# A gated scan and a binary feed-forward layer on one core: the head rebuilt, with w_norm moved from x into W_in

## The chip, the cores and the metric

The kernel runs on one core of one Trainium2 chip. The metric is the device time of the core in microseconds (us), as the median of repeated executions.

## The reference, cut to what matters

```python
# x: (8, 256, 128); W_in: (512, 128); W_dt: (256, 256); W_out: (128, 256)
h   = x * rsqrt(mean(x * x, axis=-1) + 1e-5) * w_norm
uv  = einsum('bkd,ed->bke', h, W_in)
u, z = silu(uv[..., :256]), uv[..., 256:]
lam = sigmoid(einsum('bki,ji->bkj', u, W_dt) + b_dt)
s_t = lam_t * s_(t-1) + (1 - lam_t) * u_t          # scan over k
y   = einsum('bki,di->bkd', s * silu(z), W_out)
x1  = layernorm(x + (x + y))
f   = gelu(einsum('bsd,hd->bsh', x1, bw1) + b1)    # bw = mean|w| * sign(w), H = 512
out = layernorm(x1 + einsum('bsh,dh->bsd', f, bw2) + b2)
```

## The kernel before

The 2048 rows of x are worked through in four blocks (g = 0 to 3) of 512 rows, two sequences each; a block is four tiles of 128 rows by 128 columns. Every engine has its own list of instructions, written out by hand in the order in which they are to run, and the engines are tied by semaphores. An engine that waits holds up all that stands behind it in its list.

For a block, VectorE sums the squares of the rows (`mean_squares`; for block 2 it is ScalarE), GpSimd raises them to the power -1/2 (`inverse_rms`), VectorE multiplies the rows by that (`scale_rows`, for block 3 ScalarE), and TensorE turns the four tiles (`turn_x`, for block 0 in two halves, `turn_x_first`). The turned block stands in PSUM with d on the partitions. ScalarE copies it as float32r to `hT_hi`, multiplied by w_norm, which is one number for each partition (`norm_weight`, `norm_weight_first`); VectorE makes the rest, turned block times w_norm minus `hT_hi`, as `hT_lo` (`norm_weight_low`, `norm_weight_low_first`). Both write with a stride, so that time is contiguous (`in_time`). W_in is split into `win_hi` (ScalarE) and `win_lo` (VectorE) in the same way, once. A chunk of 128 columns of u or z is then win_lo by hT_hi, win_hi by hT_hi and win_hi by hT_lo, added up in one of four PSUM banks (`high_products` and `low_product`; in block 0 the high ones by halves of 256 columns). ScalarE takes each chunk out by Silu, TensorE forms the gate, VectorE scans, and the output product, the first layernorm, the feed-forward layer and the second layernorm follow.

At the start SyncE issues all loads, one after the other on its queue: block 0 of x in two halves, W_in, w_norm, the blocks 1 and 2, W_dt, block 3, b_dt and the rest. ScalarE loads its table for Silu. TensorE waits for the identity that GpSimd makes and then transposes it 16 times into a bank that nobody reads (`WARM`), until the scaled rows come.

The order of VectorE in the head (L911 to L923) is: squares of block 0 in two halves, `scale_rows(0)` in two halves, `win_low`, squares of block 1, a wait for w_norm, both halves of the low part of block 0, `scale_rows(1)`, squares of block 3, `scale_rows(2)`, the low part of block 1.

Of the kernel before, what the change touches and what calls it, by code (L numbers as in the profile page):

```python
# [5 lines left out]
ALU = mybir.AluOpType  # L6
ACT = mybir.ActivationFunctionType
AX_X = mybir.AxisListType.X
F32 = mybir.dt.float32
F32R = mybir.dt.float32r  # L10

P = 128
# [4 lines left out]
def gated_scan_then_binary_ffn(nc, x, w_norm, W_inT, W_dtT, b_dt, W_outT, w1, w1T, b1, w2, w2T, b2, out):  # L17
# [11 lines left out]
    J = GT // P  # L29
# [31 lines left out]
    JH = J // 2  # L61
# [9 lines left out]
    WARM = 16  # L71
# [8 lines left out]
    def in_time(hT, half=None):  # L80

        tiles = hT.rearrange("d (p j) -> d j p", j=J)
        return tiles if half is None else tiles[:, half * JH:(half + 1) * JH]

    with ExitStack() as ctx:
        def sb(name, shape, dt=F32):
            return ctx.enter_context(nc.sbuf_tensor(name, shape, dt))
# [4 lines left out]
        def sem(name):  # L92
            return ctx.enter_context(nc.semaphore(name))


        wnorm_sb = sb("wnorm_sb", [P, 1])
        win_sb = sb("win_sb", [P, 2 * INNER])
        win_hi = sb("win_hi", [P, 2 * INNER], F32R)
        win_lo = sb("win_lo", [P, 2 * INNER], F32R)
# [22 lines left out]
        ones = sb("ones", [P, P])  # L122
        minus_half = sb("minus_half", [P, J])
# [50 lines left out]
        zeroed = sem("zeroed")  # L174
        ident_ready = sem("ident_ready")
# [59 lines left out]
        def _(sp):  # L235
# [6 lines left out]
            sp.dma_start(win_sb[:], W_inT).then_inc(win_in, 16)  # L242
            sp.dma_start(wnorm_sb[:], w_norm).then_inc(wnorm_in, 16)
# [4 lines left out]
            sp.dma_start(bdt_sb[:], b_dt).then_inc(bdt_in, 16)  # L248
# [104 lines left out]
        def _(act):  # L353
            def norm_weight(g):

                act.wait_ge(xT_ready, g + 1)
                if g >= 2:
                    act.wait_ge(chunk_ready, read_last("uz", g - 2))
                nc.scalar.activation(in_time(hT_hi[:, g % 2]), turn[:].rearrange("d (j p) -> d j p", j=J),
                                     ACT.Copy, scale=wnorm_sb[:, 0:1]).then_inc(hThi_ready, 1)  # L360

            def norm_weight_first(half):

                act.wait_ge([xT_first_ready, xT_ready][half], 1)
                nc.scalar.activation(in_time(hT_hi[:, 0], half), turn_first[half].rearrange("d (j p) -> d j p", j=JH),  # L365
                                     ACT.Copy, scale=wnorm_sb[:, 0:1]).then_inc([hThi_first_ready, hThi_ready][half], 1)
# [79 lines left out]

            nc.scalar.preload_act_table(ACT.Silu)
            act.wait_ge(win_in, 16)
            nc.scalar.activation(win_hi[:], win_sb[:], ACT.Copy).then_inc(winhi_ready, 1)
            act.wait_ge(wnorm_in, 16)  # L450
            norm_weight_first(0)
            norm_weight_first(1)
# [4 lines left out]
            norm_weight(1)  # L457
# [6 lines left out]
            norm_weight(2)  # L464
# [13 lines left out]
            norm_weight(3)  # L478
# [44 lines left out]
        def _(pe):  # L523
# [139 lines left out]

            pe.wait_ge(ident_ready, 1)
            for i in range(WARM):
                nc.tensor.transpose(wide[0][:, 0:P], ident[:], ident[:])  # L666
# [57 lines left out]
        def _(dve):  # L724
# [9 lines left out]

            def win_low():
                dve.wait_ge(win_in, 16)
                dve.wait_ge(winhi_ready, 1)
                nc.vector.tensor_tensor(win_lo[:], win_sb[:], win_hi[:].bitcast(F32),
                                        ALU.subtract).then_inc(winlo_ready, 1)
# [9 lines left out]
            def norm_weight_low(g):  # L749

                dve.wait_ge(hThi_ready, g + 1)
                if g >= 2:
                    dve.wait_ge(chunk_ready, read_last("uz", g - 2))
                nc.vector.scalar_tensor_tensor(out=in_time(hT_lo[:, g % 2]),  # L754
                                               in0=turn[:].rearrange("d (j p) -> d j p", j=J),
                                               scalar=wnorm_sb[:, 0:1], in1=in_time(hT_hi[:, g % 2].bitcast(F32)),
                                               op0=ALU.mult, op1=ALU.subtract).then_inc(hTlo_ready, 1)

            def norm_weight_low_first(half):

                dve.wait_ge([hThi_first_ready, hThi_ready][half], 1)
                nc.vector.scalar_tensor_tensor(out=in_time(hT_lo[:, 0], half),
                                               in0=turn_first[half].rearrange("d (j p) -> d j p", j=JH),
                                               scalar=wnorm_sb[:, 0:1], in1=in_time(hT_hi[:, 0].bitcast(F32), half),
                                               op0=ALU.mult, op1=ALU.subtract
                                               ).then_inc([hTlo_first_ready, hTlo_ready][half], 1)
# [145 lines left out]
            mean_squares(0, 2, 4)  # L912
            scale_rows(0, 0, 2)
            scale_rows(0, 2, 4)
            win_low()
            mean_squares(1)
            dve.wait_ge(wnorm_in, 16)
            norm_weight_low_first(0)
            norm_weight_low_first(1)
# [3 lines left out]
            norm_weight_low(1)  # L923
# [3 lines left out]
            norm_weight_low(2)  # L927
# [11 lines left out]
            norm_weight_low(3)  # L939
# [81 lines left out]
```

## Time and profile before

| | |
|---|---|
| median of 3 executions | 79.19 us (79.15 to 79.31) |
| span of the profiled execution, first to last instruction | 77.6 us |
| what lies around the span, by the median (79.19 - 77.6) | 1.6 us |
| TensorE busy | 64.5 us (83%) |
| VectorE busy | 61.1 us (79%) |
| ScalarE busy | 52.6 us (68%) |
| GpSimd busy | 25.4 us (33%) |

The profile is of one execution; its own time isn't given apart from its span, so the 1.6 us stand for what lies around it. Busy times count an engine's instructions without register, branch and DMA-issuing ones; the time at which an instruction starts is counted from the start of the span.

### The profile page before, as it was taken

To read this page: it belongs to the slowest core of one execution; us is meant where nothing else is said; L and a number is where in the kernel's file an instruction comes from. 1 tells how busy PE (TensorE), PEld (TensorE's weight loads), DVE (VectorE), ACT (ScalarE), POOL (GpSimd) and SP (SyncE) were. 2 spreads that over 40 slices of the span, in tenths; PEclk is the share of its full clock that TensorE was granted. 3 is DMA by queue.
4 is the path that set the end of the run, shared out by engine and by line. 5 is a ranking of instruction groups with operands and counts; after the bars stand their busy time and mean duration, and the time that the engine had idled before them with its cause. 6 is when DMAs were issued, how large, how long until landed. Compare 5 with 4: busy or idle time off the path is not lost.

```text
span 77.6 us, 1208 instructions
## 1 busy us (share of the span) xinstructions
PE 64.5 (83%) x370; PEld 52.3 (67%) x370; DVE 61.1 (79%) x170; ACT 52.6 (68%) x99; POOL 25.4 (33%) x46
## 2 busy tenths in 40 slices
PE   2998999799999979598599799991799999999200
PEld 2966983468548948294576498990799998999100
DVE  0449962999999999999479999999398519958860
ACT  6039459999979978707999996906649932991300
POOL 4060991000000000991440000793623400767730
PEclk9999999999999999999999999999999999999975
DMA  1899990000000000000000000000000030004222
GB/s 6 220 263 359 325 270 12 0 0 0 0 4 0 0 0 8 0 0 4 0 0 0 0 0 0 8 0 0 0 0 0 0 135 0 8 0 159 104 76 71
DMA packets 4198, 3.95 MB, mean 51 GB/s; under 512 B 736, under 2 KB 3168, under 8 KB 4192
## 3 DMA queue, kind: packets, MB, share of 16 engines
q1 hardware_dynamic: 4192, 3.87, 16.4%
q8 instruction: 3, 0.05, 0.3%
q14 instruction: 3, 0.02, 0.1%
HBM read 2.82 MB, written 1.05 MB: 50 GB/s over the span
## 4 chain that ended last, share of the span: by engine, by line
PE 35%; DVE 32%; POOL 11%; ACT 10%; issue 8%; POOLq 1%; DVEq 0%; ACTq 0%
PE rows L650 12%; DVE s L812 6%; DVE gated L822 5%; PE wide L666 5%; DVE s L803 4%; POOL rstd L295 3%; POOL minus_m L300 3%; ACT x L414 3%; DVE hT_lo L754 3%; PE wide L553 3%; DVE stats L828 3%; PE wide L640 2%; PE wide L638 2%; ACT lam L371 2%; PE wide L554 2%
## 5 line engine op out<-in xcount | busy, mean ns | idle before, releaser
L300 POOL TENSOR_SCALAR minus_m<-mv 128x4 f32<-128x4 f32 (+1 forms) x6 | 3.4, 562 | 38.4 <-DVE mv L831 38.4
L650 PEld LDWEIGHTS rows<-bw2T,hid 128*128 128x128 f32 x128 | 14.9, 192 | 0.3
L650 PE MATMUL rows<-bw2T,hid 128*128 128x128 f32 x128 | 15.0, 275 | 0.0
L371 ACT ACTIVATE hid<-wide,b_sb,alpha 128x512 f32<-128x512 f32 x16 | 11.5, 775 | 3.5 <-PE wide L640 3.5
L812 DVE TENSOR_TENSOR_SCAN s<-lam,s 128x256 f32<-128x256 f32 x16 | 10.2, 681 | 0.0
L553 PE MATMUL wide<-hT_hi,win_lo 128*128 128x512 f32 (+1 forms) x20 | 9.1, 455 | 0.3 <-ACT hT_hi L365 0.3
L616 PE MATMUL rows<-wout_sb,gated 128*128 128x128 f32 x64 | 8.0, 278 | 1.4 <-DVE gated L822 1.4
L616 PEld LDWEIGHTS rows<-wout_sb,gated 128*128 128x128 f32 x64 | 7.5, 192 | 2.3 <-DVE gated L822 2.2
L295 POOL TENSOR_TENSOR rstd<-vare,minus_half 128x4 f32<-128x4 f32 (+1 forms) x9 | 8.8, 983 | 0.8
L554 PE MATMUL wide<-hT_hi,win_hi 128*128 128x512 f32 (+1 forms) x20 | 8.0, 400 | 0.0
L414 ACT ACTIVATE x<-v,shift,rstd 128x128 f32<-128x128 f32 x10 | 4.3, 487 | 5.5 <-POOL shift L308 5.5
L822 DVE TENSOR_TENSOR gated<-s,z 128x1024 f32<-128x1024 f32 x4 | 7.9, 1981 | 0.0
L828 DVE BATCH_NORM_STATS2 stats<-v 128x6 f32<-128x128 f32 x32 | 7.3, 282 | 0.4
L602 PE MATMUL wide<-u,wdt_sb 128*128 128x512 f32 x16 | 7.4, 592 | 0.0
L286 POOL TENSOR_TENSOR rms_inv<-meansq,minus_half 128x4 f32<-128x4 f32 (+1 forms) x5 | 5.4, 1082 | 4.8 <-DVE meansq L732 4.5
L559 PE MATMUL wide<-hT_lo,win_hi 128*128 128x512 f32 x16 | 6.4, 410 | 0.5 <-DVE hT_lo L754 0.5
L638 PE MATMUL wide<-x1T_hi,sign 128*128 128x512 f32 x16 | 6.7, 421 | 0.0
L640 PE MATMUL wide<-x1T_lo,sign 128*128 128x512 f32 x16 | 6.3, 395 | 0.0
L853 DVE TENSOR_TENSOR x1T_lo<-turn,x1T_hi 128x512 fp32r<-128x512 f32 x4 | 2.7, 684 | 4.5 <-ACT x1T_hi L428 4.5
L371 ACT ACTIVATE lam<-wide,half_bdt 128x512 f32<-128x512 f32 x8 | 5.5, 682 | 0.6 <-PE wide L602 0.4
L803 DVE SCALAR_TENSOR_TENSOR s<-lam,u 128x512 f32<-128x512 f32 x8 | 5.4, 688 | 0.0
L629 PE MATMUL turn<-ident,x 128*128 128x128 f32 x16 | 2.6, 283 | 3.4 <-ACT x L414 3.3
(76 smaller groups left out, 125.8 us busy)
## 6 DMA issues: line engine op xcount, KB each, us to landing
x_sb<-in_x SPq DMA_DIRECT2D x3, 256.0 KB, 4.1
w_sb<-in_w SPq DMA_DIRECT2D x2, 256.0 KB, 5.6
out_y<-y SPq DMA_DIRECT2D x2, 256.0 KB, 2.0
out_y<-y SPq DMA_DIRECT2D x4, 128.0 KB, 1.7
x_sb<-in_x SPq DMA_DIRECT2D x2, 128.0 KB, 2.2
win_sb<-in_W_inT SPq DMA_DIRECT2D x1, 256.0 KB, 3.5
wdt_sb<-in_W_dtT SPq DMA_DIRECT2D x1, 256.0 KB, 4.3
w2T_sb<-in_w2T SPq DMA_DIRECT2D x1, 256.0 KB, 5.1
```

Of the source, the lines that this page charges most:

```text
L295: nc.gpsimd.tensor_tensor(dst, mid, minus_half[:, 0:dst.shape[1]], ALU.pow).then_inc(ready, 1)
L371: nc.scalar.activation(dst, wide[i % BANKS][:], func, **more).then_inc(chunk_taken, 1)
L553: nc.tensor.matmul(dst, win_lo[:, e:e + P], h, start=(half != 1), stop=False)
L554: nc.tensor.matmul(dst, win_hi[:, e:e + P], h, start=False, stop=False)
L616: last = nc.tensor.matmul(rows[n % ROW_BANKS][:, j], gated[:, g % 2, k, j], wout_sb[:, k], start=(k == 0), stop=(k == C - 1))
L638: nc.tensor.matmul(dst, w, x1T_hi[:, g % 2], start=True, stop=False)
L640: nc.tensor.matmul(dst, w, x1T_lo[:, g % 2], start=False, stop=True).then_inc(chunk_ready, 1)
L650: last = nc.tensor.matmul(rows[n % ROW_BANKS][:, j - a], hid[:, g % 2, c, j * P:(j + 1) * P], bw2T[:, c], start=(c == 0), stop=(c == HC - 1))
L803: nc.vector.scalar_tensor_tensor(out=s[:, g % 2, c], in0=lam[:, g % 2, c], scalar=1.0, in1=u[:, g, c], op0=ALU.subtract, op1=ALU.mult).the ...
L812: nc.vector.tensor_tensor_scan(s[:, g % 2, c, at], lam[:, g % 2, c, at], s[:, g % 2, c, at], 0.0, ALU.mult, ALU.subtract).then_inc(scan_do ...
L822: nc.vector.tensor_tensor(gated[:, g % 2].rearrange("d c j p -> d c p j"), s[:, g % 2].rearrange(at, j=J), z[:, g].rearrange(at, j=J), ALU ...
L828: nc.vector.bn_stats(stats[:, g, j], v[:, g, j]).then_inc(done, 1)
```

## The change

W_in, w_norm and b_dt are loaded from ScalarE's queue, ahead of its table load, and no longer from SyncE's. w_norm is multiplied into W_in when it is split: ScalarE writes `win_hi` = W_in times w_norm as float32r, VectorE `win_lo` = W_in times w_norm minus `win_hi`. The copies of the turned x (now `x_high` and `x_low`) carry no w_norm. On VectorE `win_low` stands ahead of `scale_rows(0)`, and the low parts of block 0 stand ahead of the squares of block 1. TensorE's warm-up is 10 matmuls of a tile `nought` that VectorE sets to zero, instead of 16 transposes of the identity.

```diff
--- before.py
+++ after.py
@@ -68,7 +68,7 @@
     split_gate = {2, 3}
 
     eps_by_vector = {(G - 1, 1), (G - 1, 2)}
-    WARM = 16
+    WARM = 10
 
     def unit(kind, g, piece=0):
         return rows_order.index((kind, g, piece))
@@ -239,13 +241,10 @@
 
             sp.dma_start(x_sb[:, 0, 0:JH], x_dram[0][:, 0:JH]).then_inc(x_in[0], 16)
             sp.dma_start(x_sb[:, 0, JH:J], x_dram[0][:, JH:J]).then_inc(x_rest_in, 16)
-            sp.dma_start(win_sb[:], W_inT).then_inc(win_in, 16)
-            sp.dma_start(wnorm_sb[:], w_norm).then_inc(wnorm_in, 16)
             load_x(1)
             load_x(2)
             sp.dma_start(wdt_sb[:], W_dtT.rearrange("(c p) n -> p c n", p=P)).then_inc(wdt_in, 16)
             load_x(3)
-            sp.dma_start(bdt_sb[:], b_dt).then_inc(bdt_in, 16)
             sp.dma_start(wout_sb[:], W_outT.rearrange("(c p) n -> p c n", p=P)).then_inc(wout_in, 16)
             sp.dma_start(w2T_sb[:], w2T.rearrange("(c p) d -> p c d", p=P)).then_inc(w2T_in, 16)
             sp.dma_start(w1T_sb[:], w1T).then_inc(w1T_in, 16)
@@ -351,19 +350,19 @@
 
         @block.scalar
         def _(act):
-            def norm_weight(g):
+            def x_high(g):
 
                 act.wait_ge(xT_ready, g + 1)
                 if g >= 2:
                     act.wait_ge(chunk_ready, read_last("uz", g - 2))
                 nc.scalar.activation(in_time(hT_hi[:, g % 2]), turn[:].rearrange("d (j p) -> d j p", j=J),
-                                     ACT.Copy, scale=wnorm_sb[:, 0:1]).then_inc(hThi_ready, 1)
-
-            def norm_weight_first(half):
+                                     ACT.Copy).then_inc(hThi_ready, 1)
+
+            def x_high_first(half):
 
                 act.wait_ge([xT_first_ready, xT_ready][half], 1)
                 nc.scalar.activation(in_time(hT_hi[:, 0], half), turn_first[half].rearrange("d (j p) -> d j p", j=JH),
-                                     ACT.Copy, scale=wnorm_sb[:, 0:1]).then_inc([hThi_first_ready, hThi_ready][half], 1)
+                                     ACT.Copy).then_inc([hThi_first_ready, hThi_ready][half], 1)
 
             def take(key, dst, func, **more):
                 i = nth[key]
@@ -444,24 +443,27 @@
 
 
 
+            act.dma_start(win_sb[:], W_inT).then_inc(win_in, 16)
+            act.dma_start(wnorm_sb[:], w_norm).then_inc(wnorm_in, 16)
+            act.dma_start(bdt_sb[:], b_dt).then_inc(bdt_in, 16)
             nc.scalar.preload_act_table(ACT.Silu)
+            act.wait_ge(wnorm_in, 16)
             act.wait_ge(win_in, 16)
-            nc.scalar.activation(win_hi[:], win_sb[:], ACT.Copy).then_inc(winhi_ready, 1)
-            act.wait_ge(wnorm_in, 16)
-            norm_weight_first(0)
-            norm_weight_first(1)
+            nc.scalar.activation(win_hi[:], win_sb[:], ACT.Copy, scale=wnorm_sb[:, 0:1]).then_inc(winhi_ready, 1)
+            x_high_first(0)
+            x_high_first(1)
             sums_of_squares(2)
             act.wait_ge(bdt_in, 16)
             nc.scalar.activation(half_bdt[:], bdt_sb[:], ACT.Copy, scale=0.5).then_inc(half_bdt_ready, 1)
             silus("u", 0, 0, 1)
-            norm_weight(1)
+            x_high(1)
             silus("z", 0, 0)
             act.wait_ge(wdt_in, 16)
             nc.scalar.activation(wdt_hi[:], wdt_sb[:], ACT.Copy).then_inc(wdthi_ready, 1)
             silus("z", 0, 1)
             act.wait_ge(half_bdt_ready, 1)
             gates(0, 0)
-            norm_weight(2)
+            x_high(2)
             scale_rows(3)
             gates(0, 1)
             silus("u", 1, 0)
@@ -661,9 +663,10 @@
                                  stop=True).then_inc(rows_ready, 1)
 
 
+            pe.wait_ge(nought_ready, 1)
+            for i in range(WARM):
+                nc.tensor.matmul(wide[0][:, 0:P], nought[:], nought[:], start=True, stop=True)
             pe.wait_ge(ident_ready, 1)
-            for i in range(WARM):
-                nc.tensor.transpose(wide[0][:, 0:P], ident[:], ident[:])
             turn_x_first(0)
             turn_x_first(1)
             pe.wait_ge(winhi_ready, 1)
@@ -732,11 +735,15 @@
                     nc.vector.tensor_tensor_reduce(square[:, j % 2], x_sb[:, g, j], x_sb[:, g, j], 1.0 / D, RMS_EPS,
                                                    ALU.mult, ALU.add, meansq[:, g, j:j + 1]).then_inc(meansq_ready, 1)
 
+            nc.vector.memset(nought[:], 0.0).then_inc(nought_ready, 1)
+
             def win_low():
                 dve.wait_ge(win_in, 16)
+                dve.wait_ge(wnorm_in, 16)
                 dve.wait_ge(winhi_ready, 1)
-                nc.vector.tensor_tensor(win_lo[:], win_sb[:], win_hi[:].bitcast(F32),
-                                        ALU.subtract).then_inc(winlo_ready, 1)
+                nc.vector.scalar_tensor_tensor(out=win_lo[:], in0=win_sb[:], scalar=wnorm_sb[:, 0:1],
+                                               in1=win_hi[:].bitcast(F32), op0=ALU.mult,
+                                               op1=ALU.subtract).then_inc(winlo_ready, 1)
 
             def scale_rows(g, a=0, b=J):
                 dve.wait_ge(rms_ready, J * g + b)
@@ -746,24 +753,20 @@
                                         rms_inv[:, g, a:b, None].to_broadcast([P, b - a, D]),
                                         ALU.mult).then_inc(xs_ready[g], b - a)
 
-            def norm_weight_low(g):
+            def x_low(g):
 
                 dve.wait_ge(hThi_ready, g + 1)
                 if g >= 2:
                     dve.wait_ge(chunk_ready, read_last("uz", g - 2))
-                nc.vector.scalar_tensor_tensor(out=in_time(hT_lo[:, g % 2]),
-                                               in0=turn[:].rearrange("d (j p) -> d j p", j=J),
-                                               scalar=wnorm_sb[:, 0:1], in1=in_time(hT_hi[:, g % 2].bitcast(F32)),
-                                               op0=ALU.mult, op1=ALU.subtract).then_inc(hTlo_ready, 1)
-
-            def norm_weight_low_first(half):
+                nc.vector.tensor_tensor(in_time(hT_lo[:, g % 2]), turn[:].rearrange("d (j p) -> d j p", j=J),
+                                        in_time(hT_hi[:, g % 2].bitcast(F32)), ALU.subtract).then_inc(hTlo_ready, 1)
+
+            def x_low_first(half):
 
                 dve.wait_ge([hThi_first_ready, hThi_ready][half], 1)
-                nc.vector.scalar_tensor_tensor(out=in_time(hT_lo[:, 0], half),
-                                               in0=turn_first[half].rearrange("d (j p) -> d j p", j=JH),
-                                               scalar=wnorm_sb[:, 0:1], in1=in_time(hT_hi[:, 0].bitcast(F32), half),
-                                               op0=ALU.mult, op1=ALU.subtract
-                                               ).then_inc([hTlo_first_ready, hTlo_ready][half], 1)
+                nc.vector.tensor_tensor(in_time(hT_lo[:, 0], half), turn_first[half].rearrange("d (j p) -> d j p", j=JH),
+                                        in_time(hT_hi[:, 0].bitcast(F32), half), ALU.subtract
+                                        ).then_inc([hTlo_first_ready, hTlo_ready][half], 1)
 
             def lambdas(g, *chunks):
 
@@ -910,21 +913,20 @@
 
             mean_squares(0, 0, 2)
             mean_squares(0, 2, 4)
+            win_low()
             scale_rows(0, 0, 2)
             scale_rows(0, 2, 4)
-            win_low()
+            x_low_first(0)
+            x_low_first(1)
             mean_squares(1)
-            dve.wait_ge(wnorm_in, 16)
-            norm_weight_low_first(0)
-            norm_weight_low_first(1)
             scale_rows(1)
             mean_squares(3)
             scale_rows(2)
-            norm_weight_low(1)
+            x_low(1)
             scales_of_w1()
             sums_of_w2()
             lambdas(0, 0)
-            norm_weight_low(2)
+            x_low(2)
             drive(0, 0)
             wdt_low()
             scan(0, 0)
```

## Rows read from the trace of the kernel before

**Rows 1.** The page, slices of the span: VectorE and the DMA engines, busy tenths.
```profile
DVE  0449962999999999999479999999398519958860
...
DMA  1899990000000000000000000000000030004222
```

**Rows 2.** The chain that ended last: start us, us, engine, tile, line.
```profile
1.51 3.67 PE wide L666 x16
...
6.76 0.45 PE wide L553
...
11.35 0.45 PE turn L529 x4
11.83 1.19 ACT hT_hi L359
13.04 1.16 DVE hT_lo L754
```

**Rows 3.** Timeline 0 to 16 us: start us, us, engine, line, operation, [idle before <-releaser].
```profile
0.72 1.28 ACT L447 ACT_TABLE_LOAD   x1 [0.72 <-PEq L1011]
0.72 0.38 SPq L240 DMA_DIRECT2D x_sb<-in_x  x1
...
1.16 0.42 SPq L241 DMA_DIRECT2D x_sb<-in_x  x1
...
1.63 0.42 SPq L242 DMA_DIRECT2D win_sb<-in_W_inT  x1
2.10 0.43 SPq L243 DMA_DIRECT2D wnorm_sb<-in_w_norm  x1
...
3.00 0.29 DVE L732 CUSTOM_DVE_ANT_0 square<-x_sb 128x128 f32<-128x128 f32 x1 [3.00 <-DMA x_sb<-in_x]
...
4.62 0.42 DVE L745 TENSOR_TENSOR xs<-x_sb,rms_inv 128x256 f32<-128x256 f32 x1 [0.67 <-POOL rms_inv L286]
...
5.11 0.69 PE L536 MATMUL turn<-ident,xs 128*128 128x128 f32 x2
5.16 0.63 ACT L449 ACTIVATE win_hi<-win_sb 128x512 fp32r<-128x512 f32 x1 [3.16 <-DMA win_sb<-in_W_inT]
...
5.89 0.69 DVE L738 TENSOR_TENSOR win_lo<-win_sb,win_hi 128x512 fp32r<-128x512 f32 x1 [0.17 <-ACT win_hi L449]
...
7.63 1.01 POOL L286 TENSOR_TENSOR rms_inv<-meansq,minus_half 128x4 f32<-128x4 f32 x1 [2.43 <-DVE meansq L732]
...
9.44 0.20 ACT L455 ACTIVATE half_bdt<-bdt_sb 128x2 f32<-128x2 f32 x1 [0.94 <-DMA bdt_sb<-in_b_dt]
```

**Rows 4.** DMA issues of the whole span: count, KB each, median us to landing.
```profile
x_sb<-in_x SPq DMA_DIRECT2D x2, 128.0 KB, 2.2
win_sb<-in_W_inT SPq DMA_DIRECT2D x1, 256.0 KB, 3.5
...
wnorm_sb<-in_w_norm SPq DMA_DIRECT2D x1, 0.5 KB, 3.2
```

**Rows 5.** Stretches of 1 us: span, PE, PEld, DVE, ACT, POOL busy, PEclk, DMA share, GB/s.
```profile
2.00:3.00 1.00, 1.00 (x6) 1.00 (x6) 0.00 (x0) 0.01 (x1) 0.00 (x0) 1.00 0.85 256
3.00:4.00 1.00, 1.00 (x7) 1.00 (x6) 0.96 (x8) 0.00 (x0) 0.31 (x1) 1.00 0.97 201
4.00:5.00 1.00, 1.00 (x6) 0.78 (x4) 0.38 (x1) 0.00 (x0) 1.00 (x2) 1.00 1.00 240
```

**Rows 6.** Groups with shapes kept apart: count | busy us, mean ns | idle before.
```profile
L371 ACT ACTIVATE hid<-wide,b_sb,alpha 128x512 f32<-128x512 f32 x16 | 11.5, 775 | 3.5 <-PE wide L640 3.5
...
L822 DVE TENSOR_TENSOR gated<-s,z 128x1024 f32<-128x1024 f32 x4 | 7.9, 1981 | 0.0
...
L371 ACT ACTIVATE lam<-wide,half_bdt 128x512 f32<-128x512 f32 x8 | 5.5, 682 | 0.6 <-PE wide L602 0.4 <-PE wide L594 0.2
L803 DVE SCALAR_TENSOR_TENSOR s<-lam,u 128x512 f32<-128x512 f32 x8 | 5.4, 688 | 0.0
...
L529 PE MATMUL turn<-ident,xs 128*128 128x128 f32 x12 | 1.8, 274 | 0.6 <-issue 0.6
```

More of the change, by code:

```diff
@@ L122, in gated_scan_then_binary_ffn @@
         ones = sb("ones", [P, P])
+        nought = sb("nought", [P, P])
         minus_half = sb("minus_half", [P, J])
@@ L174, in gated_scan_then_binary_ffn @@
         zeroed = sem("zeroed")
+        nought_ready = sem("nought_ready")
         ident_ready = sem("ident_ready")
@@ L477, in _ @@
             lambdas(1, 1)
-            norm_weight(3)
+            x_high(3)
             silus("z", 1, 1)
@@ L938, in _ @@
             drive(1, 1)
-            norm_weight_low(3)
+            x_low(3)
             scan(1, 1)
```

## The prediction

> **What bounds the kernel now.** I read the page's busy rows first [rows 1]: VectorE is full nearly everywhere between slice 10 and slice 33 of 40, and no input is moved after slice 6. So nothing late in the kernel waits for a load, and all of it hangs on when the head delivers. The chain that ended last [rows 2] says so too: from the 16 warm-up transposes it goes through the first transposes and `hT_hi` to the products from 6.76 on, the transposes of block 1 (four in 0.45), `hT_hi` (1.19), `hT_lo` (1.16), and then VectorE's stream. The rows left out between 6.76 and 11.35 are products that follow each other without a gap. The reader is to see that each step shown from there on starts within 0.05 of the end of the one before, so that there is no gap here in which a late head would vanish. I therefore count a shift of the first product (6.76) one for one to the end.
>
> The head itself is in the timeline [rows 3]. The first square starts at 3.00, when the first half of block 0 has landed; VectorE waits 0.67 for the power of the row sums and scales the rows at **4.62** (call this S), TensorE transposes at 5.11, ScalarE copies at 5.90, and the first product runs at 6.76, which is S + 2.14. The split of W_in (`win_hi` at 5.16, `win_lo` at 5.89 to 6.58) lies beside this chain: it ends just before it is wanted. It is in the 0.67 of idle before 4.62 that the change wants to put `win_lo` (0.69).
>
> When do the loads land? Issue time plus time to landing [rows 4]: the two x halves 0.72 + 2.2 = 2.9 and 1.16 + 2.2 = 3.4; W_in 1.63 + 3.5 = 5.1; w_norm 2.10 + 3.2 = 5.3. The DMA share is 0.85 to 1.00 from 2 to 5 us [rows 5]: the DMA engines are full while these loads run.
>
> **The change, part by part.** *Loads.* ScalarE issues three loads first, 0.43 us each by SyncE's issues [rows 3], so from 0.72 to 2.0; the table load (1.28) follows, 2.0 to 3.3. W_in is issued 0.9 us sooner, w_norm (at 1.15) 0.95, b_dt (at 1.6) 2.9. On SyncE blocks 1 and 2 move up by two issues (0.9), everything behind b_dt by three (1.3), so that block 1 is issued at 1.6 and competes too. Nothing waited for b_dt but `half_bdt` (0.94, ended at 9.44 [rows 3]); it is not on the chain, which runs through the products then [rows 2]: worth nothing.
>
> Let M be the time at which W_in and w_norm have both landed; `win_hi` now waits for both. Lower bound: 2.2 us is the landing of a 128 KB half [rows 4], and 128 KB more at 256 GB/s [rows 5] takes 0.5, so W_in 0.72 + 2.7 = 3.4, w_norm 1.15 + 2.2 = 3.35, and the table load ends at 3.3: M is at least 3.4. Upper bound: no gain at all, 5.3. Between: W_in and block 0 together are 524 KB (2 x 262); from 2.0 on the engines moved 256 KB by 3.0, 201 more by 4.0, and the last 67 at 240 GB/s by 4.3 [rows 5]. Landing is seen some 0.3 behind the bytes (about 262 KB moved by 3.0, the second half landed at 3.4), and two queues may overlap better than one, by how much no row shows. I take **M = 4.2**, near the middle of the bounds.
>
> The Trainium skill ("DMA: Bandwidth & Descriptors", section on issuing engines not being separate DMA queues) says that loads started by different engines end on the same DMA engines and interleave, and that only issue time is saved. The full DMA share at 2 to 5 us agrees; by that rule alone W_in gains at most the 0.9 of issue, M = 4.4, and the sum below would be 0.2 more.
>
> *Split of W_in.* `win_hi` gets a per-partition scale. What such an operand costs shows in equal shapes on ScalarE [rows 6]: `lam` with a bias column takes 682 ns, `hid` with scale and bias columns 775: 0.09 for the one more. So 0.63 becomes 0.72. `win_lo` becomes a scalar_tensor_tensor, 0.69 by the row of `s` [rows 6] against 0.69 for the subtraction [rows 3]: nothing. Handing over from ScalarE to VectorE takes 0.1 (5.79 to 5.89). So `win_hi` 4.25 to 4.97, `win_lo` 5.07 to 5.76, and only then may VectorE scale the rows of block 0, because `win_low` now stands ahead of them in its order: **S = 5.78 instead of 4.62, +1.16**. At the bounds: M = 3.4 gives S = 5.0 (+0.4); M = 5.3 gives 6.9 (+2.3). Behind the waiting `win_low` on VectorE are both `scale_rows(0)`, and all of TensorE waits for those. The cover was the 0.67 of idle, and it hides all only if M is at most 3.0, which even the lower bound excludes.
>
> x itself gets later as well, as W_in's packets go between its own. Its way needs 4.62 - 3.00 = 1.62 from landing to S, so it stays hidden behind `win_lo` if the first half lands by 4.15; I add nothing, and count the rest to the upper end.
>
> *Copies of block x.* Without the scale column `hT_hi` saves 0.09: on the path three times, first half, block 1, block 2 (`hT_lo` of block 2 starts right after it); block 3 isn't waited for. **-0.27.** `hT_lo` turns from scalar_tensor_tensor to tensor_tensor. Contiguous forms of the two take 0.69 alike (`s`, `win_lo`); the 1.16 comes with the strided write, and `gated`, a strided tensor_tensor of 1024, takes 1.98, 0.99 per 512 [rows 6]. So the saving of one is 0 to 0.17 (twice on the path, blocks 1 and 2), and 0.47 if the stride cost nothing more; I take 0, since the same bytes are written in the same steps.
>
> *Order on VectorE.* The squares of block 1 come after both `x_low_first`. With S = 5.78: first `hT_hi` near 7.1 (S + 1.28), low parts done near 9.1, four squares of at most 0.29 by 10.3, power (1.01) by 11.4, `scale_rows(1)` (0.7) by 12.2; the transposes of block 1 stood at 11.35 and move to about 12.5. Hidden by 0.3, which a later landing of block 1 would not use up either; up to 0.3 if my squares and copies are too short.
>
> *Warm-up.* A memset on VectorE lets it begin near 0.95, not 1.51. The 16 transposes took 3.67, 0.23 each; ten zero matmuls at that pace end at 3.3. Then TensorE idles until S + 0.5 = 6.3; before, the warm-up ran up to the transposes (5.18). The granted clock reads 1.00 in these stretches [rows 5], but the transposes of block 1 are 0.11 apart (four in 0.45 [rows 2]), and the first two of x take 0.69 where 0.27 + 0.11 = 0.39 would do by the later ones [rows 2, 6]: the engine ran there at 1.2 GHz of its 1.2 and 2.4, after 3.7 us of unbroken transposes. If it stood at 2.4 at the new transposes: -0.3. If it were still at 1.2 in the products: the 256-column products, whose stretch would be their columns by 1.2 GHz = 0.21, stand at 0.23 or so already and might lose nothing; 512-column ones need 0.43 at 1.2 GHz against 0.21, and four transposes 0.9 instead of 0.45: with three such products, up to +1.1 until block 1 is turned. A shorter warm-up and a longer idle speak for the lower level; I take **+0.1**, with -0.3 and +1.1 as bounds.
>
> **Sum:** +1.16 - 0.27 + 0.1 = **+1.0**. The profiled execution spans 77.6; what lies around the span is 79.19 - 77.6 = 1.6 to the median. So a span of 78.6 and a time of **80.2 us**.
>
> **Rivals.**
> (A) *Forecast:* W_in, at M of 3.8 to 4.6, holds VectorE, +0.6 to +1.5 (79.8 to 80.7). Chance 0.48.
> (B) *Other side: W_in lands at once, and the clock is up.* M = 3.4, +0.4, -0.27 for the copies, -0.3 for transposes at 2.4 GHz, and 0.1 of the strided `hT_lo`: -0.3, 78.9. For it: 2.2 us to landing for the earliest loads. Against: a full DMA share. It decides at M of about 3.6 with the fast transposes, 3.3 without. Chance 0.2: faster 0.13, within 0.2% 0.05, just slower 0.02.
> In it sits the Trainium skill's rule that transposes don't count as activity for TensorE's clock ("TensorE: Matmul & The Clock Gate", Part 4). The 0.69 after 16 transposes agrees with it. As a mechanism here: the zero matmuls do what the transposes couldn't, -0.3 for transposes and no 0.1 for products, 79.8 with my M. I give this effect 0.3 inside the cases above and below.
> (C) *Loads collide badly:* x's halves and w_norm land near 5, S = 6.4 to 6.9, +1.5 to +2.1, 80.7 to 81.3. For it: W_in took 3.5 us behind 256 KB. Chance 0.12.
> (D) *The clock falls:* (A) plus 0.4 to 1.1 of slow 512-column products, 80.6 to 81.3. Against: products fill TensorE from the first on. Chance 0.1.
> (E) *The head's shift doesn't matter, the change doesn't do what it is for:* slack further on swallows the delay, while -0.27 and up to -0.34 from `hT_lo` remain: 78.8 to 79.3. Against: the gapless chain [rows 2]. Chance 0.1: faster 0.05, same 0.04, slower 0.01.
>
> **Numbers.** 0.2% (0.16 us) is about what a measurement here can tell from no change. Faster 0.18, same 0.09, slower 0.73. The range for 8 in 10 is 78.9 to 81.3: it takes in (B) and the upper ends of (C) and (D). The likeliest case alone: 79.8 to 80.7.
>
> **What would show it.** In the changed kernel's timeline: VectorE's `win_lo` ending right before `xs` of block 0, and the idle before it ended by `win_hi`; `win_hi` released by a load, near 4.2; `xs` near 5.8; first product near 7.9; warm-up ended near 3.3 and a wait of about 3 us; the first two transposes in 0.69 or 0.39; `hT_hi` at 1.11 and `hT_lo` at 1.16. I am wrong if `win_hi` starts before 3.6, if the squares start after 4.2, if `hT_lo` drops below 1.0, or if the end moves by another amount than the first product.

## The result, and the profile after

The changed kernel takes 82.39 us (median of four executions, 81.52 to 83.00), against 79.25 (79.15 to 81.48) for the kernel before on the same chip. The ratio is 1.029, with a 95% interval of 1.022 to 1.036: it is slower, by 2.3 us by the ratio and 3.1 by the medians. I had forecast +1.0, and 81.3 at most. Executions of one kernel lie up to 2.9 us apart here; the ratios leave out those more than 1.5% above the fastest of the same kernel, the medians and ranges hold all.

The head of the changed kernel, from its timeline (start us, us, engine, line, operation, idle before and who ended it):

```profile
0.72 0.40 ACTq L446 DMA_DIRECT2D win_sb<-in_W_inT  x1
...
1.04 4.64 PE L668 MATMUL wide<-nought 128*128 128x128 f32 x20 [1.04 <-DVE nought L738]
...
3.89 0.29 DVE L735 CUSTOM_DVE_ANT_0 square<-x_sb 128x128 f32<-128x128 f32 x1 [2.90 <-DMA x_sb<-in_x]
...
4.72 0.72 ACT L452 ACTIVATE win_hi<-win_sb,wnorm_sb 128x512 fp32r<-128x512 f32 x1 [1.32 <-DMA wnorm_sb<-in_w_norm]
...
5.58 0.75 DVE L744 SCALAR_TENSOR_TENSOR win_lo<-win_sb,wnorm_sb,win_hi 128x512 fp32r<-128x512 f32 x1 [0.55 <-ACT win_hi L452]
6.25 0.75 DVE L752 TENSOR_TENSOR xs<-x_sb,rms_inv 128x256 f32<-128x256 f32 x2
...
6.82 0.66 PE L538 MATMUL turn<-ident,xs 128*128 128x128 f32 x2 [1.14 <-DVE xs L752]
...
7.51 0.62 ACT L364 ACTIVATE hT_hi<-turn 128x256 fp32r<-128x256 f32 x1 [2.07 <-PE turn L538]
...
8.28 0.56 PE L555 MATMUL wide<-hT_hi,win_lo 128*128 128x256 f32 x1 [0.37 <-ACT hT_hi L364]
...
11.19 1.04 PE L561 MATMUL wide<-hT_lo,win_hi 128*128 128x512 f32 x2
...
15.08 1.13 DVE L761 TENSOR_TENSOR hT_lo<-turn,hT_hi 128x512 fp32r<-128x512 f32 x1 [1.31 <-ACT hT_hi L358]
```

These answer to [rows 3]. The first square starts at 3.89, not 3.00. `win_hi` waits for w_norm until 4.72. VectorE finishes `win_lo` and only then scales the rows, at 6.25 (4.62 before, +1.63), and the first product comes at 8.28 (6.76 before, +1.52). The loads, with the median time to landing [rows 4]:

```profile
win_sb<-in_W_inT ACTq DMA_DIRECT2D x1, 256.0 KB, 3.4
x_sb<-in_x SPq DMA_DIRECT2D x2, 128.0 KB, 3.2
...
wnorm_sb<-in_w_norm ACTq DMA_DIRECT2D x1, 0.5 KB, 3.5
```

W_in landed at 0.72 + 3.4 = 4.1, w_norm at 1.15 + 3.5 = 4.65, and a half of x took 3.2 us instead of 2.2.

The chain that ended last shows two places more, the products of the head and the stretch after 57 us:

```profile
11.38 0.85 PE wide L561 x2
...
13.50 0.45 PE turn L531 x4
13.97 1.09 ACT hT_hi L358
...
55.34 1.25 ACT x L413 x3
56.64 0.65 PE turn L631 x4
57.30 2.97 PE rows L618 x16
60.26 0.43 PE wide L640
...
62.55 3.57 PE rows L652 x32
...
78.13 0.35 DVE y L883
```

The same places of the kernel before, first TensorE's wait in its timeline, then its chain:

```profile
54.80 0.66 PE L629 MATMUL turn<-ident,x 128*128 128x128 f32 x4 [2.15 <-ACT x L414]
```

```profile
53.50 1.26 ACT x L414 x3
...
55.46 1.79 PE rows L616 x16
...
74.70 0.35 DVE y L880
```

The two products of 512 columns take 0.85 (0.46 in the kernel before), and `hT_hi` of block 1 starts at 13.97, 2.14 after its start in [rows 2], although the first product was 1.52 late. Up to the copies of block 2 into `x1` (55.34, before at 53.50) 0.3 comes back, and the kernel is 1.84 behind. Then the 16 output products take 2.97; the kernel before needed 1.79 for them. The last normalisation starts at 78.13, before at 74.70: 3.4 behind. So 3.4 = 1.5 (late first product) + 0.6 (products of the head) - 0.3 + 1.6 (after 57 us). This is the budget of the one execution profiled, of 82.86 us, and so larger than the 2.3 of the ratio. The granted clock names the second place:

```profile
5.00:10.00 5.00, 3.49 (x15) 2.85 (x14) 3.29 (x14) 2.68 (x12) 1.06 (x2) 1.00 1.07 341
10.00:15.00 5.00, 5.00 (x21) 4.12 (x21) 2.40 (x12) 2.12 (x4) 4.06 (x4) 1.00 0.23 68
...
55.00:60.00 5.00, 3.36 (x21) 3.36 (x21) 2.96 (x11) 2.85 (x6) 1.69 (x4) 0.77 0.00 0
60.00:65.00 5.00, 5.00 (x34) 4.55 (x33) 3.43 (x14) 3.78 (x8) 1.60 (x2) 0.89 0.00 0
```

In 55 to 60 us it is 0.77, a mix of the two levels. TensorE had waited 2.15 us before 56.64, as in the kernel before; the four transposes right behind the wait still take 0.65 (0.66 before), and the 16 products behind them ran at 1.2 GHz for the most part. In 5 to 15 us the column reads 1.00, yet the products lie 0.43 apart where 0.23 is their pace at 2.4 GHz. The durations are to be believed there; other runs below show the fall in the column too.

### The profile page after: what moved, and what is told of

It is laid out like the page before. It is cut to its first block, busy times and chain, and to the rows that moved or that the text cites. A ratio compares the mean times of both kernels' runs of the same rounds, so it can differ in the third digit from the quotient of the medians.

```text
span 81.0 us, 1217 instructions
## 1 busy us (share of the span) xinstructions
PE 67.4 (83%) x374; PEld 55.8 (69%) x374; DVE 61.0 (75%) x171; ACT 51.9 (64%) x99; POOL 25.3 (31%) x46
## 4 chain that ended last, share of the span: by engine, by line
DVE 32%; PE 31%; POOL 11%; ACT 9%; issue 8%; DMA 4%; POOLq 1%; DVEq 0%; ACTq 0%
PE rows L652 11%; DVE s L815 6%; DVE gated L825 5%; DVE s L806 4%; DMA x_sb<-in_x 4%; PE rows L618 4%; POOL rstd L294 3%; POOL minus_m L299 3%; ACT x L413 3%; DVE hT_lo L761 3%; PE wide L555 3%; PE wide L640 3%; PE wide L642 3%; DVE stats L831 2%; PE wide L556 2%
## 5 line engine op out<-in xcount | busy, mean ns | idle before, releaser
L618 PE MATMUL rows<-wout_sb,gated 128*128 128x128 f32 x64 | 9.2, 304 | 1.4 <-DVE gated L825 1.4
L618 PEld LDWEIGHTS rows<-wout_sb,gated 128*128 128x128 f32 x64 | 8.6, 215 | 2.4 <-DVE gated L825 2.3
L561 PE MATMUL wide<-hT_lo,win_hi 128*128 128x512 f32 x16 | 6.9, 446 | 0.3 <-DVE hT_lo L761 0.3
L370 ACT ACTIVATE u<-wide 128x512 f32<-128x512 f32 x8 | 4.6, 594 | 2.7 <-PE wide L561 2.5
L555 PEld LDWEIGHTS wide<-hT_hi,win_lo 128*128 128x128 f32 x20 | 4.8, 238 | 1.6 <-issue 1.2
```

Of the source, the lines that this page charges most:

```text
L370: nc.scalar.activation(dst, wide[i % BANKS][:], func, **more).then_inc(chunk_taken, 1)
L555: nc.tensor.matmul(dst, win_lo[:, e:e + P], h, start=(half != 1), stop=False)
L618: last = nc.tensor.matmul(rows[n % ROW_BANKS][:, j], gated[:, g % 2, k, j], wout_sb[:, k], start=(k == 0), stop=(k == C - 1))
```

## The experiments

Each version was run beside the kernel before on the same chip, and its ratio is to that; the kernel before has medians of 79.45 to 81.47 us there. Theories: L, the place of the loads costs; O, the new order on VectorE costs; K, the clock costs in the head; F, the clock falls after the wait near 54 us. Each table entry is the median (lowest to highest), then the ratio with its 95% interval.

| run | us | ratio |
|---|---|---|
| e1_loads | 82.15 (81.17 to 82.80) | 1.033 (1.027 to 1.039) |
| e2_warm | 80.18 (79.09 to 81.98) | 1.002 (0.995 to 1.009) |
| e3_norm | 78.84 (78.79 to 81.15) | 0.994 (0.990 to 0.998) |
| e4_order | 80.84 (79.92 to 82.31) | 1.008 (1.003 to 1.014) |
| e5_loads_back | 82.44 (82.35 to 83.15) | 1.040 (1.035 to 1.045) |
| e6_warm13 | 81.84 (80.31 to 82.91) | 1.012 (1.005 to 1.020) |
| e7_fill | 80.93 (80.63 to 81.61) | 1.021 (1.016 to 1.027) |
| e8_norm_fill | 78.96 (78.83 to 81.29) | 0.994 (0.991 to 0.997) |
| e9_tiny | 79.97 (79.46 to 80.74) | 1.005 (1.002 to 1.009) |
| e10_both | 80.62 (80.52 to 81.46) | 1.014 (1.007 to 1.020) |
| e11_late | 81.41 (80.12 to 82.92) | 1.009 (1.003 to 1.014) |
| e12_wait | 80.81 (80.47 to 82.35) | 1.018 (1.012 to 1.025) |

**e1_loads: the loads alone, on the kernel before.**

```diff
-            sp.dma_start(win_sb[:], W_inT).then_inc(win_in, 16)
-            sp.dma_start(wnorm_sb[:], w_norm).then_inc(wnorm_in, 16)
-            sp.dma_start(bdt_sb[:], b_dt).then_inc(bdt_in, 16)
+            act.dma_start(win_sb[:], W_inT).then_inc(win_in, 16)
+            act.dma_start(wnorm_sb[:], w_norm).then_inc(wnorm_in, 16)
+            act.dma_start(bdt_sb[:], b_dt).then_inc(bdt_in, 16)
             nc.scalar.preload_act_table(ACT.Silu)
```

> The kernel before with its three small-issue loads (W_in, w_norm, b_dt) moved to ScalarE's queue, and nothing else. Theory L (the loads cost the most): W_in's packets go between those of x, so the first square starts at 3.9 instead of 3.00 and the first product at 7.6 instead of 6.76; time 80.1. Theory O (the loads alone are harmless, the new order on VectorE costs): first square at 3.0 to 3.2, time 79.2 to 79.4. Theory K (the clock costs the most): the warm-up of 16 transposes ends at 5.2 as before, the idle time behind it grows by the delay of x, and the clock rises later; then more than the head's delay is lost at the end.

In its six executions this edit alone loses as much as the whole change. Timeline, then stretches:

```profile
3.89 0.29 DVE L732 CUSTOM_DVE_ANT_0 square<-x_sb 128x128 f32<-128x128 f32 x1 [3.89 <-DMA x_sb<-in_x]
...
5.40 0.42 DVE L745 TENSOR_TENSOR xs<-x_sb,rms_inv 128x256 f32<-128x256 f32 x1
...
5.88 0.44 PE L536 MATMUL turn<-ident,xs 128*128 128x128 f32 x2 [0.70 <-DVE xs L745]
...
7.62 0.46 PE L553 MATMUL wide<-hT_hi,win_lo 128*128 128x256 f32 x1 [0.21 <-DVE win_lo L738]
...
10.44 1.03 PE L559 MATMUL wide<-hT_lo,win_hi 128*128 128x512 f32 x2
```

```profile
5.00:10.00 5.00, 3.44 (x16) 2.70 (x16) 4.22 (x18) 2.61 (x11) 2.51 (x5) 0.90 1.04 319
10.00:15.00 5.00, 5.00 (x19) 3.41 (x18) 2.50 (x11) 2.94 (x5) 2.71 (x2) 0.76 0.39 113
...
55.00:60.00 5.00, 3.93 (x21) 3.93 (x22) 2.39 (x10) 2.28 (x5) 2.25 (x4) 0.68 0.00 0
```

Square 3.89 and product 7.62 as theory L had them, but the time is 2 us above its 80.1. The rest is the clock: 0.90 and 0.76 in 5 to 15 us, 0.68 in 55 to 60. Theory K's pattern, more lost at the end than in the head, is there beside L. All six executions have a mean granted clock of 0.94 to 0.98; e11 below, with nearly the same edit, shows what the late loads cost when the clock stays up.

**e2_warm: the warm-up alone, on the kernel before.**

```diff
-            pe.wait_ge(ident_ready, 1)
-            for i in range(WARM):
-                nc.tensor.transpose(wide[0][:, 0:P], ident[:], ident[:])
+            pe.wait_ge(nought_ready, 1)
+            for i in range(WARM):
+                nc.tensor.matmul(wide[0][:, 0:P], nought[:], nought[:], start=True, stop=True)
+            pe.wait_ge(ident_ready, 1)
```

> The kernel before with the new warm-up alone: 10 float32 matmuls of a zeroed tile from 1.0 us on, in place of 16 transposes. In the changed kernel these are 20 instructions of 0.23 us, so they end at 5.7, after the first scaled rows are ready (5.0). Theory L and theory O: the head stays within 0.5 of before (transposes 0.5 later because the warm-up overruns them), time 79.2 to 79.8, and the clock is at its upper level by the first products. Theory K: if zero data or matmuls don't keep the clock up, the 512-column products after 9.5 are 0.43 apart and the time is above 80.

No measurable change by the ratio (1.002, from 0.995 to 1.009), though the median is 80.18. The 20 instructions end near 5.2, the first two transposes then take 0.41, and the products start at 6.57. Matmuls of zeros raise the clock as well as the transposes did. But in the profiled execution (80.41 us) the 16 output products take 2.79 behind a wait of 2.16, not 1.79: the clock falls there although the head is on time.

**e3_norm: w_norm in the split alone.** The changed kernel with the three loads and the warm-up back as they were before (their edits in reverse), and the order on VectorE too:

```diff
-            win_low()
             scale_rows(0, 0, 2)
             scale_rows(0, 2, 4)
-            x_low_first(0)
-            x_low_first(1)
+            win_low()
             mean_squares(1)
+            x_low_first(0)
+            x_low_first(1)
```

> w_norm multiplied into the split of W_in, with loads, order on VectorE and warm-up as before. By the terms of the prediction: win_hi waits for w_norm (0.2 later) and takes 0.09 more, so the first product moves from 6.76 to about 7.0, and the copies give 0.09 back three times: time 79.0 to 79.2. Theories L, O and K all leave this one near no change; a clear loss would be a fourth cause, the wait for w_norm.

Faster, 0.994, the only part of the change that gains, and the fastest version of all: 78.84, under both kernels. Expected were 79.0 to 79.2 and a first product near 7.0; it came at 6.41, 0.35 before that of the kernel before, as x was scaled at 4.41, the first transposes took 0.52 instead of 0.69, and w_norm was there at 4.69. The last normalisation starts at 74.05, 0.65 sooner, so 0.3 is left for the copies, and that is what I had priced.

**e4_order: the changed kernel with the old order on VectorE.** The edit is the diff shown for e3 and nothing else; loads and warm-up stay changed.

> The changed kernel with win_low and the squares of block 1 back where they stood on VectorE. Theory O: the rows of block 0 are scaled at 5.5 (3.89 + 1.62) instead of 6.25 and the first product comes at 7.7 instead of 8.28, so 0.6 us of the loss comes back: the time falls from 81.7 to 81.1. Theory L: win_lo then ends at about 6.7 with W_in landing as late as now and the product still needs it, so 0.5 to 0.6 comes back too, and the other 1.5 stay. Theory K: the gap behind the warm-up shrinks, the clock rises sooner, more than 1.2 us comes back.

The rows are scaled at 5.61 and the first product comes at 7.48, 0.8 sooner than in the changed kernel, and the ratio falls from 1.029 to 1.008. By the ratio 1.6 us come back, against the 0.6 of theories O and L and the 1.2 or more of K. The head itself gives 0.8; the rest is the clock: the lowest three executions (79.9 to 80.1) have a mean granted clock of 0.98 to 1.00, the other three (81.5 to 82.3) 0.94 to 0.95.

**e5_loads_back: the changed kernel with the loads back on SyncE's queue** (order and warm-up changed).

> The changed kernel with the three loads back on SyncE's queue; order on VectorE, w_norm in W_in and warm-up as changed. If the loads' place is the main cause (theory L), the first square is back at 3.0, but win_low, ahead of scale_rows(0), then waits for w_norm at 4.7 to 5.3 and the rows are scaled at 6.3 to 6.9, so by itself this gives nothing back: 81.5 to 82.4. If the order on VectorE costs nothing by itself (rival), the first product returns to 6.8 and the time to 79.2.

```profile
2.91 0.29 DVE L735 CUSTOM_DVE_ANT_0 square<-x_sb 128x128 f32<-128x128 f32 x1 [1.93 <-DMA x_sb<-in_x]
...
4.72 0.72 ACT L452 ACTIVATE win_hi<-win_sb,wnorm_sb 128x512 fp32r<-128x512 f32 x1 [2.71 <-DMA wnorm_sb<-in_w_norm]
...
5.58 0.75 DVE L744 SCALAR_TENSOR_TENSOR win_lo<-win_sb,wnorm_sb,win_hi 128x512 fp32r<-128x512 f32 x1 [1.71 <-ACT win_hi L452]
...
6.25 0.75 DVE L752 TENSOR_TENSOR xs<-x_sb,rms_inv 128x256 f32<-128x256 f32 x2
...
8.03 0.44 PE L555 MATMUL wide<-hT_hi,win_lo 128*128 128x256 f32 x1 [0.53 <-ACT hT_hi L367]
```

This head tells most. x is back on time (2.91), and yet `win_hi` starts at 4.72 and the rows are scaled at 6.25, the two very times of the changed kernel. So the move to ScalarE's queue brought M **nothing**: it is 4.7 either way, set by w_norm (here issued at 2.10), and the order on VectorE makes S late by itself: e3, with the old order and w_norm there at the same time, scales the rows at 4.41. The expected time just missed (81.5 to 82.4 against 82.44), the rival failed. The first product comes 0.86 late in e1, 1.27 in e5 and 1.52 with both edits, so most of the two delays lies side by side and doesn't add.

**e6_warm13, e7_fill and e10_both: the clock taken away.** On the changed kernel, a longer warm-up (`WARM = 13`), idle matmuls in the wait before `turn_x1(2)`, and both:

```diff
-    WARM = 10
+    WARM = 13
...
             def turn_x1(g):
+                if g == 2:
+                    pe.wait_ge(x1hi_ready, g)
+                    pe.wait_ge(x1lo_ready, g)
+                    for i in range(8):
+                        nc.tensor.matmul(turn[:, 0:P], ident[:], ident[:], start=True, stop=True)
                 pe.wait_ge(x1_ready[g], J)
```

> The changed kernel with 13 warm-up matmuls instead of 10 (26 instructions, 1.0 to about 6.9), so that the idle time of TensorE ahead of the first transposes is gone. Theory K (the low clock in the head is part of the loss): the granted clock reaches its upper level before the first products, the products of 512 columns are 0.23 apart and about 0.6 us come back: 81.1 against 81.7. Rival (the head's clock costs nothing): the same time as the changed kernel.

> The changed kernel with 8 idle float32 matmuls (16 instructions, 1.8 us) in TensorE's 2.15 us wait for the normalised rows of block 2, near 54.5. Theory F (the second part of the loss is a fall of the clock after this wait, which comes in some executions only): the granted clock stays at 1.00 from 55 to 65, the 16 output products after the wait take 1.8 instead of 3.0, and the median falls from 82.4 to about 81.2. Rival (the fall has another cause): the clock still drops near 57 and the time stays.

> The changed kernel with 13 warm-up matmuls and the 8 idle matmuls together. If the loss is the sum of three terms (late rows, the clock in the head, the clock after the wait near 54), this removes the last two and leaves the first: all executions near 80.3 to 80.5, 1.2 above the kernel before, with no stretch of lower clock before the last stores. Rival (a further cause): it stays above 81.

e6 puts the head right (512-column products two in 0.64 again, 80.31 at the lowest), but not the stretch near 57 (16 output products in 2.75 in its profile), so its median only drops to 81.84, not to the expected 81.1. e7 puts that stretch right and not the head: 80.93, all six between 80.63 and 81.61. With both, five of six executions lie in 80.52 to 80.82 (the sixth 81.46), a little above the expected 80.3 to 80.5. TensorE in e7 after the filled wait, then the stretches of e10:

```profile
53.93 1.95 PE L627 MATMUL turn<-ident 128*128 128x128 f32 x16
56.27 0.66 PE L636 MATMUL turn<-ident,x 128*128 128x128 f32 x4 [0.39 <-ACT x L413]
56.76 1.95 PE L618 MATMUL rows<-wout_sb,gated 128*128 128x128 f32 x16
```

```profile
5.00:10.00 5.00, 4.46 (x22) 3.79 (x21) 3.56 (x15) 2.82 (x12) 1.04 (x2) 1.00 1.04 336
10.00:15.00 5.00, 5.00 (x21) 3.42 (x20) 2.91 (x13) 2.86 (x5) 4.06 (x4) 1.00 0.34 97
...
55.00:60.00 5.00, 4.62 (x34) 4.12 (x33) 3.68 (x16) 3.21 (x7) 2.24 (x4) 1.00 0.00 0
```

The budget closes as far as the intervals tell: e10 is 1.1 (0.6 to 1.6) above the kernel before by its ratio. Its profile says the same: the first product is 1.41 late (8.17), the last normalisation 1.14 (75.84), the late rows less the cheaper copies. The other 1.2 of the ratio (1.8 of the median, 82.39 to 80.62) is the clock, part in the head, part after 57.

**e8_norm_fill: e3 with the same idle matmuls.**

> w_norm in the split of W_in alone (loads, order and warm-up as before) and the same 8 idle matmuls in TensorE's wait near 52.5. Theory F: all executions lie close to 78.8, without the ones at 80.7 to 81.6 that the kernel before and its variant show; ratio to the undisturbed executions of before 0.994 to 0.995. Rival: idle matmuls delay the transposes of block 2 and cost 0.1 to 0.3, and the spread stays.

The same ratio as e3 (0.994): the idle matmuls cost nothing. But the spread didn't vanish as I expected: two of twelve executions stand at 81.1 and 81.3 although their mean granted clock is 1.00. The kernel before does the same: 13 of its 65 executions in these experiments took 81.3 to 81.6 at a mean clock of 0.975 to 1.00. So there is a further loss of some 2.3 us that the clock doesn't show, in some executions and under either kernel; what it is stays open.

**e9_tiny: e8 with w_norm alone, 0.5 KB, issued by ScalarE ahead of its table load.**

```diff
-            sp.dma_start(wnorm_sb[:], w_norm).then_inc(wnorm_in, 16)
+            act.dma_start(wnorm_sb[:], w_norm).then_inc(wnorm_in, 16)
             nc.scalar.preload_act_table(ACT.Silu)
```

> w_norm in the split of W_in and the idle matmuls, and of the loads w_norm alone (0.5 KB) issued from ScalarE's queue ahead of the table load; W_in and b_dt stay on SyncE's. If only W_in's bytes delay x, w_norm lands by 3.3, win_hi starts when W_in lands (0.1 to 0.2 sooner than in the variant with all loads on SyncE's queue), the squares still start at 3.0 and the time is 78.7 to 78.85. If any load on a second queue delays x, the squares start later than 3.2 and the time is 79.2 or more.

```profile
3.40 0.29 DVE L739 CUSTOM_DVE_ANT_0 square<-x_sb 128x128 f32<-128x128 f32 x1 [2.42 <-DMA x_sb<-in_x]
...
4.51 0.72 ACT L452 ACTIVATE win_hi<-win_sb,wnorm_sb 128x512 fp32r<-128x512 f32 x1 [2.08 <-DMA win_sb<-in_W_inT]
...
6.90 0.45 PE L555 MATMUL wide<-hT_hi,win_lo 128*128 128x256 f32 x1 [0.27 <-DVE win_lo L748]
```

`win_hi` indeed starts a little sooner (4.51, on W_in's landing), but x comes at 3.40 instead of 3.05, the first product at 6.90 instead of 6.54, and the kernel loses 0.9 against e8 (1.005 against 0.994), the rest of it again where the granted clock is 0.81 and 0.84 in 5 to 15 us. I expected only W_in's bytes to matter; even half a kilobyte on the second queue goes with a later x. (Blocks 1 and 2 are also issued 0.47 us sooner here; e12 below, with block 1 issued at 1.63 and the first half of x on time, speaks against that as the reason.)

**e11_late and e12_wait: the loads of e1, issued later.** In e11 the three stand behind the table load; e12 has the wait for the identity too:

```diff
             nc.scalar.preload_act_table(ACT.Silu)
+            act.wait_ge(ident_ready, 1)
+            act.dma_start(win_sb[:], W_inT).then_inc(win_in, 16)
...
```

> The kernel before with its three loads moved to ScalarE's queue, but issued behind the table load, from 2.0 us on instead of 0.72. If it is the sharing of the DMA engines while x is under way that costs (W_in issued together with x's first half), x now lands at 3.0 as before, the first product comes at 6.7 to 7.1 and the time is 79.2 to 79.5. If a second queue by itself slows x, the squares still start near 3.9 and the time stays above 80.5.

> The kernel before with its three loads on ScalarE's queue behind a wait for the identity (ready at 1.46), since the table load alone did not hold the issue back. W_in is then issued near 1.5, as on SyncE's queue (1.63). If issuing beside the first half of x is what costs, the first square starts at 3.0 to 3.1, the first product at 6.8 to 7.0 and undisturbed executions take 79.1 to 79.4. If a second queue by itself costs, the square starts after 3.3 and the time is above 79.6.

Its time, 80.1 at the lowest, is below the 80.5 of the second reading and above the 79.5 of the first, and e11 doesn't test what it was made for: the table load doesn't hold the issue back (W_in goes out at 0.75 while the table loads to 2.0), and x stays late (3.69). But it splits e1's loss. Six of its twelve executions take 80.1 to 80.9 at a clock of 0.98, 0.7 above the kernel before by the ratio; in the profile of one of them the first product comes at 7.34 (+0.58), the 512-column products take 0.64 and the 16 output products 1.79. The other six take 82.0 to 82.9 at 0.94 to 0.96, much as e1's do. So some 0.7 to 0.9 of e1's 2.6 us is the late head, and the rest is the clock. e12 does delay the issue:

```profile
1.49 0.41 ACTq L446 DMA_DIRECT2D win_sb<-in_W_inT  x1
...
2.91 0.29 DVE L733 CUSTOM_DVE_ANT_0 square<-x_sb 128x128 f32<-128x128 f32 x1 [2.91 <-DMA x_sb<-in_x]
...
4.33 0.29 DVE L733 CUSTOM_DVE_ANT_0 square<-x_sb 128x128 f32<-128x128 f32 x1 [0.90 <-DMA x_sb<-in_x]
...
5.94 0.63 ACT L450 ACTIVATE win_hi<-win_sb 128x512 fp32r<-128x512 f32 x1 [3.94 <-DMA win_sb<-in_W_inT]
...
7.72 0.55 PE L554 MATMUL wide<-hT_hi,win_lo 128*128 128x256 f32 x1 [0.71 <-ACT hT_hi L362]
```

The first half of x is on time (2.91), the second, under way beside W_in, comes at 4.33 after 0.90 of idle (3.4 before), and W_in itself lands at 5.9, later than the 5.1 of [rows 3], though issued 0.14 sooner. The likeliest reading, not tested apart, is that a load on the second queue not only delays what it runs beside but loses its place ahead of blocks 1 and 2 as well: it took 4.4 us from its issue, against 2.8 to 3.5 on SyncE's queue. Expected was 79.1 to 79.4; it is 80.5 at the least.

## Why the prediction was wrong

*The direction and the mechanism of the head were right.* `win_low` holds `scale_rows(0)`, x comes later behind W_in's packets but stays hidden (5.40 in e1, 6.25 with the new order), the chain passes the delay on, and no cover is left.

*The arrival M was mis-sized:* 4.2 by the bytes, 4.72 measured. The byte count holds for W_in (landed at 4.1), but `win_hi` waits for w_norm too, which landed at 4.65, 3.5 after its issue. Between my bounds I had reckoned with the bytes of W_in and block 0 alone, and given w_norm nothing but a lower bound, the landing of an x half. With the handover at 0.14 and `win_lo` at 0.75 instead of 0.69, S became 6.25, +1.63 against my +1.16. Yet the changed kernel without its clock losses (e10) is 1.1 (0.6 to 1.6) slower, where my sum without the clock was +0.9: this step was too small, but isn't what broke the forecast.

*The copies were right:* `hT_hi` 1.10 on average against 1.20, 0.62 against 0.72 for the first half, and `hT_lo` 1.10 to 1.13 against 1.16. In e3 they bring 0.3 (0.65 at the end less 0.35 at the first product), where I had 0.27.

*The warm-up step failed in its count:* I took ten matmuls for ten instructions of 0.23; a float32 matmul of 128 columns is two, so that 20 run from 1.04 to 5.68. The idle time before the transposes was 1.14 and not 3, so my reason for the lower level was wrong. The level was right in the profile of the changed kernel (first two transposes 0.66) and not in those of e4, e5 and e7 with the same warm-up (0.41): it changes from one execution to the next.

*The clock step is what failed.* I took +0.1 out of -0.3 to +1.1, and bounded it at the turning of block 1. Measured, the head lost 2.14 - 1.52 = 0.6 to it, and 1.2 more went at the 16 output products after 57 us, with 0.4 on the products behind them. That second place wasn't in the prediction at all. There is a wait of 2.15 us for `x1` ahead of it in the kernel before, too; it appears in no row I chose, and the argument "one for one to the end" took for granted that everything after the head would run at its old pace. In these traces the wait is a condition of the fall: in the four profiles with it filled (e7 to e10) the 16 output products take 1.79. It is not enough for it: of the ten profiles with it unfilled, six show 2.75 to 3.28 (the changed kernel, e1, e2, e4, e5, e6) and four 1.79 (the kernel before, e3, e11, e12). Rival (D) had the mechanism, at 0.1 and for the head alone.

*Why the clock falls there in nearly all executions of some variants and few of others is not settled.* In the kernel before it stays at 1.00 in the profile shown, but 18 of its 65 executions in the experiments have a mean clock of 0.96 or less and stand at 80.4 to 81.9, so it meets the same kind of fall at times. The changed kernel's wait ends 1.8 us later (56.64 against 54.80), but that doesn't decide it: in e12 the wait ends at 55.98 and the clock stays up, in e1 it ends at 56.07 and in e2 at 54.56, and the clock falls. So the change made the fall more frequent (all four executions of the changed kernel have a mean clock of 0.94 to 0.97), and how it did so is open.

*The two rules.* The Trainium skill ("DMA: Bandwidth & Descriptors", section on issuing engines not being separate DMA queues) says that loads from several engines interleave on the same DMA engines. The traces agree: W_in, issued 0.9 us sooner, landed at 4.1 against 4.5 to 5.1 from SyncE's queue, and x, beside it, 0.9 later. w_norm, which `win_hi` had to wait for, landed at 4.65 against 4.7 (e5), no gain. Its other rule ("TensorE: Matmul & The Clock Gate", Part 4), that transposes don't count as activity for the clock, is contradicted here: in e1 TensorE does 16 transposes and nothing else up to 5.2, and the next two, at 5.88, take 0.44, the pace of 2.4 GHz, where 0.69 is that of 1.2. The measurement decides; the 0.69 in [rows 3] doesn't show that transposes can't raise the clock, as I had read it.

## What to carry to other kernels

Issuing a load from another engine gains little: W_in landed 0.4 to 1.0 us sooner for an issue 0.9 us sooner, the load beside it came 0.9 us later, and in e12 W_in itself came later. If one small load is waited for (w_norm), ask for its landing and not for that of the large one. Before an instruction that waits is put ahead of others on an in-order engine, work out when its last input lands in the kernel as it is. And a shift of the head is not only a shift: list TensorE's longer waits too, as the one of 2.15 us here cost the clock behind it in some executions, and 1.8 us of idle matmuls in it cost nothing that was measured (e8 against e3). Where executions of one kernel fall into groups, compare the groups: the same loads cost 0.7 us in half of e11's executions and 2.6 in e1's.

## What the runs showed of the hardware

A load issued on a second queue at the same time as the first half of x made it later: the first square started at 3.40 with 0.5 KB beside it and at 3.69 to 4.10 with W_in beside it, against 2.88 to 3.05 with none. Issued at 1.49 (e12), W_in left the first half alone (2.91) and made the second late (4.33). ScalarE issued a load at 0.75 us while its table load ran from 0.72 to 2.0. A float32 matmul of 128 columns stood in the trace as two instructions, a transpose as one. After 16 transposes and nothing else TensorE ran at its upper level (two transposes in 0.44, e1). And the column of the granted clock read 1.00 in the first 15 us of the changed kernel while products of 512 columns ran at 0.43, so in the head of a kernel the durations are the surer witness.
